# Stacks of query and key terms read back one head-half at a time: 16 DMAs of 8 neighbouring rows for 8 DMAs of 16 spread rows

## The chip, the cores and the metric

One core of one Trainium2 chip runs the whole program. The metric is the time of one execution on the device in microseconds (us), here the median of 3 runs. A kernel's profile comes from one further recorded execution of the same program.

## The reference

Four sequences of 512 tokens, width 128, pass through four blocks of a transformer in turn. The change touches only the first three attentions, whose scores the kernel computes nearly in fp32: cross attention on a context of 154 tokens, causal self attention, cross attention again.

```python
# block L0, and twice in block L1 (self, then cross); 16 heads of 8 features
q = (x   @ wq + bq).reshape(B, 512, 16, 8)
k = (src @ wk + bk).reshape(B, nk,  16, 8)      # src is the context (nk=154) or x (nk=512)
s = einsum('bqhd,bkhd->bhqk', q, k) / sqrt(8)   # causal mask, or pad mask
o = einsum('bhqk,bkhd->bqhd', softmax(s), v)
x = norm(x + o @ wo + bo)
# then: experts (top 2 of 8), two quantized attentions (self, cross), a gated feed-forward,
# an attention with grouped heads of 64, a second gated feed-forward
```

## The kernel before

**Units.** The program is written engine by engine, with semaphores between them. A unit is one sequence in one stage. The exact stage consists of units 0 to 3 (cross attention L0), 4 to 7 (causal self attention, SELF) and 8 to 11 (cross attention, CROSS). Experts (MOE), quantized attentions, feed-forwards and grouped attention follow and are not touched.

**Terms and stacks.** To keep nearly fp32 accuracy with bf16 matmuls, each fp32 query and key is split into three bf16 terms (`split`, on VectorE, which raises `parts_ready`). A score is the sum of eight products of terms, listed in `Q_TERMS` and `K_TERMS` (lines 50 and 51). Contraction over 8 products times 8 features gives 64 rows (`STACK`), so that a pair of heads fills all 128 partitions: one head's products on partitions 0 to 63, the other's on 64 to 127. The heads are held as 8 pairs (`PAIRS`).

**How the stacks are built.** SyncE (SP) does it, in the loop over `EXACT_UNITS` from line 788. For each unit it waits for the three terms of the keys, stores them to DRAM by three DMAs (line 814), does the same for the queries, and then reads both back: `read_keys` (line 793) issues one DMA per product, 8 in all (line 799), and `read_queries` (line 801) issues 8 more (line 803). A DRAM tensor of terms has the shape [16 rows, 3 terms, 8 pairs, tokens]; rows 0 to 7 are the features of the first head of each pair, rows 8 to 15 those of the second. A read of product n copies all 16 rows of one term to partitions n, n+8, n+16, ... n+120:

```python
for n, term in enumerate(Q_TERMS):
    sp.dma_start(q_stack[n::PRODUCTS, u % 2, pairs, :], scratch["q"].ap()[:, term, pairs, :])
```

A read of 512 tokens and 8 pairs moves 8 KB per row, 128 KB in all; a read of context keys (160 columns) moves 40 KB.

**The order on SP.** SP works strictly in program order: three key stores, three query stores, 8 key reads, 8 query reads, each group behind its wait. In unit 4 the key reads stand ahead of the query stores. From unit 2 on the reads of unit u also wait until unit u-2 no longer uses the buffer (`scoresT_ready`), which is when unit u-1 begins; both stacks have two buffers. In unit 0 the query reads are in two sets, the first two pairs (`q_first`) and the other six (`q_stacked`), and the key reads are issued by ScalarE (line 1487) instead. After unit 5 SP clears two DRAM tensors (line 836), after unit 9 it loads the experts' weights (lines 840 to 845).

**Who waits for the stacks.** TensorE, in `scores_exact` (line 1078): ahead of the first score step of unit u it waits for all reads of both stacks (lines 1083 to 1087), and in unit 0 ahead of the second group of heads for `q_stacked` (line 1093). These score steps stand early in TensorE's order: `place_steps` puts the steps of the next unit's first group into the slots of the unit before, beginning 3 slots before its last group. A slot is one block of transposed scores (`scores_transposed`), and TensorE too works strictly in order, so whatever stands behind a waiting step waits with it, the next slots' transposed scores among it. The projections Q and K of the next unit stand one and two slots after the start of a unit. GpSimd waits for `k_stacked` in its item "kt" (line 2167), which copies the last 26 keys of a context.

Of the kernel before, what the change touches and what calls it, by code (L numbers as in the profile page):

```python
# [8 lines left out]
HEADS, HD = 16, 8  # L9
# [39 lines left out]

Q_TERMS = [0, 0, 1, 0, 2, 1, 1, 2]  # L50
K_TERMS = [0, 1, 0, 2, 0, 1, 2, 1]
PRODUCTS = len(Q_TERMS)
STACK = PRODUCTS * HD

# [340 lines left out]
def build(nc, io, out):  # L397
# [3 lines left out]
    with ctx:  # L401
# [83 lines left out]
        def place(area, at):  # L485

            def put(shape, dt=fp32):
# [8 lines left out]
                if len(shape) == 2:  # L496
# [20 lines left out]
        q_stack = put([P, 2, PAIRS, TOKENS], bf16)  # L517
        k_stack_ctx = put([P, 2, PAIRS, P + 32], bf16)
# [67 lines left out]
        scratch = {side: nc.dram_tensor(f"{side}_terms", [2 * HD, 3, PAIRS, TOKENS], bf16)  # L586
                   for side in "qk"}

        k_terms_ctx = nc.dram_tensor("k_terms_ctx", [2 * HD, 3, PAIRS, P + 32], bf16)
# [9 lines left out]
        q_first = sem("q_first")  # L599
# [22 lines left out]
        q_out = sem("q_out")  # L622
        k_out = sem("k_out")
        q_stacked = sem("q_stacked")
        k_stacked = sem("k_stacked")
# [158 lines left out]
        with nc.Block() as block:  # L784

            @block.sync
            def _(sp):
                for u in EXACT_UNITS:
                    width = P + 32 if is_cross(u) else TOKENS
                    keys = (k_stack_ctx if is_cross(u) else k_stack)[:, u % 2, :, :]  # L790
                    k_terms_of = (k_terms_ctx if is_cross(u) else scratch["k"]).ap()

                    def read_keys():
                        sp.wait_ge(k_out, 48 * (u + 1))
                        if u >= 2 and u != SELF * B:

                            sp.wait_ge(scoresT_ready, FIRST_SLOT[u - 1])
                        for n, term in enumerate(K_TERMS):
                            sp.dma_start(keys[n::PRODUCTS, :, :], k_terms_of[:, term, :, :]).then_inc(k_stacked, 16)

                    def read_queries(pairs, stacked):
                        for n, term in enumerate(Q_TERMS):
                            sp.dma_start(q_stack[n::PRODUCTS, u % 2, pairs, :], scratch["q"].ap()[:, term, pairs, :])\
                                .then_inc(stacked, 16)

                    for side in "kq":
                        wide, terms_of = (width, k_terms_of) if side == "k" else (TOKENS, scratch["q"].ap())
                        done, stacked = (k_out, k_stacked) if side == "k" else (q_out, q_stacked)
                        sp.wait_ge(parts_ready, 2 * u + (1 if side == "k" else 2))
                        if u:  # L810
                            sp.wait_ge(stacked, 16 * PRODUCTS * u)

                        for t in range(3):
                            sp.dma_start(terms_of[:, t, :, :].rearrange("r c k -> c r k"), parts[side][:, t, 0:wide])\
                                .then_inc(done, 16)
                        if u == SELF * B and side == "k":

                            read_keys()
                    if u and u != SELF * B:
                        read_keys()  # L820
                    sp.wait_ge(q_out, 48 * (u + 1))
                    if u >= 2:

                        sp.wait_ge(scoresT_ready, FIRST_SLOT[u - 1])
                    if u == 0:

                        read_queries(slice(0, 2), q_first)
                    read_queries(slice(0 if u else 2, PAIRS), q_stacked)
                    if u == 0:
                        for dst, src in [(e_b2[:, :], io["L1_xattn_e_b2"]), (ff_w1[:, :], io["L2_xattn_ff_w1"]),  # L830
                                         (ff_w2[:, :, :], io["L2_xattn_ff_w2"].rearrange("(c p) d -> p c d", p=P))]:
                            sp.dma_start(dst, src).then_inc(ff_in, 16)
                    if u == 5:

                        for g in range(2):
                            sp.dma_start(by_expert[g].ap().rearrange("(n p) d -> p n d", p=P),
                                         zeros[:, :].unsqueeze(1).to_broadcast([P, EXPERT_BLOCKS, D])).then_inc(rows_zeroed, 16)
                    if u == 9:

                        sp.dma_start(e_all[:, :, 0:FF], io["L1_xattn_e_w1"].rearrange("e d f -> d e f")).then_inc(expert_in, 16)  # L840
                        for e in range(EXPERTS):
                            sp.dma_start(e_all[:, e, FF:2 * FF].rearrange("p (c d) -> p c d", d=D),
                                         io["L1_xattn_e_w2"][e].rearrange("(c p) d -> p c d", p=P)).then_inc(expert_in, 16)
                        sp.dma_start(e_all[:, :, 2 * FF:], io["b1_cols"].rearrange("p (e c) -> p e c", c=CH))\
                            .then_inc(expert_in, 16)
# [58 lines left out]
                for i in range(GQ_HEADS // 2 * B):  # L904
                    b, n = i // (GQ_HEADS // 2), i % (GQ_HEADS // 2)
# [19 lines left out]
            def _(pe):  # L925
# [152 lines left out]
                def scores_exact(u, i):  # L1078

                    c, n = exact_steps(u)[i]  # L1080
                    at_step = STEP_BASE[u] + i
                    if i == 0:
                        pe.wait_ge(k_stacked, 16 * PRODUCTS * (u + 1))
                        if u:
                            pe.wait_ge(q_stacked, 16 * PRODUCTS * (u + 1))
                        else:
                            pe.wait_ge(q_first, 16 * PRODUCTS)
                        if stage(u) == L0:
                            pe.wait_ge(pad_ready, u + 1)
                        if is_causal(u):  # L1090
                            pe.wait_ge(masks_ready, 1)
                    if u == 0 and i == PER_GROUP[0]:
                        pe.wait_ge(q_stacked, 16 * PRODUCTS)
                    if at_step >= 2:
                        pe.wait_ge(top_ready, at_step - 1)

                    banks = [(half_rows(s), score[at_step % 2][:, s, :]) for s in range(2)]
                    if is_cross(u):
                        for j in range(2):
                            t, of = 2 * n + j, slice(j * CTX, (j + 1) * CTX)  # L1100
                            for r, bank in banks:
                                ins = nc.tensor.matmul(bank[:, of], q_stack[r, u % 2, c, t * P:(t + 1) * P],
                                                       k_stack_ctx[r, u % 2, c, 0:CTX], start=True, stop=(stage(u) != L0))
                            if stage(u) == L0:
                                for r, bank in banks:
                                    ins = nc.tensor.matmul(bank[:, of], ones_pad[r, :], pad_rows[r, u % 2, :],  # L1106
                                                           start=False, stop=True)
                    else:
                        width = P * (n + 1)
                        for r, bank in banks:  # L1110
                            nc.tensor.matmul(bank[:, 0:width], q_stack[r, u % 2, c, n * P:(n + 1) * P],
                                             k_stack[r, u % 2, c, 0:width], start=True, stop=False)
                        for h in range(2):
                            for r, bank in banks:
                                ins = nc.tensor.matmul(bank[:, width - P:width], unit_halves[r, h, :], causal[r, h, :],
                                                       start=False, stop=(h == 1))
                    ins.then_inc(scores_ready, 1)
# [251 lines left out]
                for i in range(GROUPED * B + 8):  # L1369
# [11 lines left out]
                    for z in range(2):  # L1381
                        n = i - 6 - z
# [12 lines left out]
            def _(act):  # L1395
# [87 lines left out]
                for it in BEFORE[0]:  # L1483
                    item(*it)
                act.wait_ge(k_out, 48)
                for n, term in enumerate(K_TERMS):
                    act.dma_start(k_stack_ctx[n::PRODUCTS, 0, :, :], k_terms_ctx.ap()[:, term, :, :]).then_inc(k_stacked, 16)
                item("tops", 0, 0)
                for w, (u, g, _, pieces) in enumerate(BLOCKS):
                    n = w - FIRST_SLOT[u]  # L1490
# [50 lines left out]
                for i in range(len(QUANT_STEPS)):  # L1541
                    u, t, a, h, heads = quant_step(i)
# [42 lines left out]
                for i in range(GROUPED * B + 8):  # L1585
# [14 lines left out]
                    for z in range(2):  # L1600
                        n = i - 6 - z
# [515 lines left out]
            def _(pool):  # L2117
# [15 lines left out]
                def item(name, u, n=None):  # L2133
# [30 lines left out]
                        ins.then_inc(pad_ready, 1)  # L2164
                        pool.wait_ge(pad_ready, b + 1)
                    elif name == "kt":
                        pool.wait_ge(k_stacked, 16 * PRODUCTS * (u + 1))
                        two = k_stack_ctx[:, u % 2, :, :].rearrange("p (g z) k -> p g z k", z=2)
                        for s in range(2):
                            r = slice(s * STACK, (s + 1) * STACK)  # L2170
# [188 lines left out]
```

## Time and profile before

| | |
|---|---|
| median of 3 runs | 1574.01 us (1567.88 to 1581.58) |
| the profiled execution | 1581.58 us, of which span 1579.7 us |
| TensorE (PE) | 1094.4 us busy, 69% |
| VectorE (DVE) | 1106.9 us busy, 70% |
| ScalarE (ACT) | 894.6 us busy, 57% |
| GpSimd (POOL) | 680.2 us busy, 43% |
| mean granted TensorE clock | 0.821 of full speed |
| the exact stage (units 0 to 11) | about the first 540 us of the span |
| reads of query stacks, line 803 | 104 DMAs |
| reads of key stacks, lines 799 and 1487 | 88 and 8 DMAs |

Busy shares are means over stages with different limits. SPq and ACTq in the profile are SyncE's and ScalarE's DMA-issuing instructions: their duration is the time that the sequencer spends on the issue, not that of the transfer. "Landing" is from the start of an issue to the last byte.

### The profile page before, as it was taken

The numbers are of one execution on the slowest core, as the hardware profiler recorded it, in microseconds if no ns is written. First come the engines' busy times: TensorE is split into PE (matmuls) and PEld (weight loads), VectorE is DVE, ScalarE is ACT, GpSimd is POOL, SyncE is SP. The second block draws the span as 40 slices with busy tenths as digits, with TensorE's granted clock in tenths as the row PEclk, the third lists the DMA queues.
The fourth block names the chain that finished last, engine by engine and source line by source line (L and its number), as shares of the span: only waits on it lengthen the run. The fifth ranks groups of instructions, "written<-read, shape, count | busy, mean of one in ns | idle before, by whom it ended". The sixth has DMA issues, their size and how long they took to land.

```text
span 1579.7 us, 28586 instructions
## 1 busy us (share of the span) xinstructions
PE 1094.4 (69%) x9344; PEld 593.5 (38%) x9344; DVE 1106.9 (70%) x3126; ACT 894.6 (57%) x2546; POOL 680.2 (43%) x1054
## 2 busy tenths in 40 slices
PE   2788888887788797845353545444358778888888
PEld 1333344444333286831120212222235435454545
DVE  2687777777788653579898999877765656666523
ACT  1555445555554464567676797988852344646531
POOL 3321011011011415558888887877750354445310
PEclk9999999999999998975555555555569799999989
DMA  6113142101341112156555576655630121201000
GB/s 194 50 53 89 48 134 74 49 28 49 95 110 49 42 39 84 54 155 120 99 106 102 101 129 110 126 102 107 108 61 14 28 48 35 49 20 44 1 1 27
DMA packets 263827, 115.85 MB, mean 73 GB/s; under 512 B 216056, under 2 KB 252544, under 8 KB 261504
## 3 DMA queue, kind: packets, MB, share of 16 engines
q1 hardware_dynamic: 258720, 107.61, 30.4%
q0 software_dynamic: 2048, 4.20, 0.9%
q10 hardware_dynamic: 2912, 2.22, 0.5%
q8 instruction: 75, 1.23, 0.3%
q14 instruction: 72, 0.59, 0.1%
HBM read 38.80 MB, written 16.45 MB: 35 GB/s over the span
## 4 chain that ended last, share of the span: by engine, by line
PE 34%; POOL 20%; DVE 19%; issue 15%; ACT 9%; DMA 2%; SPq 1%; POOLq 0%; ACTq 0%; DVEq 0%
POOL arena L2261 12%; ACT arena L1555 4%; PE acc L1173 3%; DVE minus_top L1953 2%; POOL inv_total L2250 2%; PE trans L1145 2%; PE misc L995 2%; PE misc L1001 2%; PE trans L1297 2%; ACT arena L1502 2%; PE score L1309 2%; PE score L1311 2%; DVE arena L1720 2%; DVE top_score L2037 1%; PE trans L1151 1%
## 5 line engine op out<-in xcount | busy, mean ns | idle before, releaser
L2261 POOL TENSOR_SCALAR arena<-arena,inv_total 128x512 f16<-128x512 f32 (+1 forms) x512 | 299.9, 586 | 57.3 <-DVE inv_total L2031 16.7
L1953 DVE TENSOR_REDUCE minus_top<-score 128x4 f32<-128x616 f32 (+4 forms) x256 | 200.5, 802 | 97.2 <-PE score L1106 39.9
L2127 POOL TENSOR_TENSOR rstd<-spread,minus_half 128x4 f32<-128x4 f32 x36 | 37.6, 1044 | 497.5 <-DVE spread L1636 422.0
L1555 ACT ACTIVATE arena<-score,minus_top,exp_scale 128x512 f32<-128x512 f32 (+1 forms) x340 | 210.4, 625 | 17.6 <-POOL arena L2261 7.7
L1502 ACT ACTIVATE arena<-trans 128x512 f32<-128x512 f32 x240 | 134.4, 596 | 111.9 <-PE trans L1151 108.7
L1593 ACT ACTIVATE arena<-arena,minus_top 128x154 f32<-128x154 f32 x256 | 105.1, 412 | 129.0 <-DVE minus_top L2096 128.8
L1254 PE MATMUL score<-arena 32*128 32x512 bf16 (+1 forms) x340 | 69.0, 458 | 142.9 <-ACT arena L1555 141.7
L2037 DVE TENSOR_REDUCE top_score<-score 128x2 f32<-128x1024 f32 (+1 forms) x128 | 135.6, 1060 | 0.6 <-PE score L1254 0.5
L2281 POOL TENSOR_TENSOR arena<-arena,inv_total 128x512 f32<-128x512 f32 x64 | 66.5, 1040 | 143.8 <-DVE inv_total L2104 129.9
L1555 ACT ACTIVATE arena<-trans,minus_top,exp_scale 128x154 f32<-128x154 f32 (+1 forms) x172 | 105.5, 620 | 16.5 <-POOL arena L2261 11.9
L2091 DVE CUSTOM_DVE_ANT_0 arena<-score,arena 128x154 f32<-128x154 f32 x256 | 66.0, 314 | 60.8 <-PE score L1334 60.3
L2020 DVE TENSOR_SCALAR arena<-arena 128x1024 bf16<-128x1024 f16 x192 | 103.1, 537 | 5.8 <-DMA arena<-arena 5.6
L1546 ACT ACTIVATE minus_top<-top_score,exp_scale 128x2 f32<-128x2 f32 (+1 forms) x192 | 56.5, 294 | 61.2 <-DVE top_score L2037 60.8
L1254 PEld LDWEIGHTS score<-arena 32*128 32x128 bf16 x340 | 14.3, 102 | 194.1 <-ACT arena L1555 177.0
L1254 PE MATMUL trans<-arena 32*128 32x154 bf16 (+1 forms) x172 | 34.9, 454 | 72.3 <-ACT arena L1555 72.2
L1173 PE MATMUL acc<-arena 128*32 128x512 f32 (+3 forms) x768 | 80.8, 509 | 4.7 <-issue 4.0
L1273 PE MATMUL acc<-arena 128*32 128x128 bf16 x1536 | 59.2, 307 | 27.9 <-DVE oT L2045 15.3
L1520 ACT ACTIVATE arena<-score,arena 128x128 f32<-128x128 f32 x184 | 52.2, 369 | 42.1 <-PE score L1210 42.0
L1502 ACT ACTIVATE arena<-trans,arena 128x512 f32<-128x512 f32 x80 | 52.2, 686 | 28.0 <-PE trans L1151 26.8
L2037 DVE TENSOR_REDUCE top_score<-trans 128x2 f32<-128x1024 f32 (+1 forms) x64 | 67.4, 1053 | 0.0
L1555 ACT ACTIVATION_READ_ACCUMULATOR arena<-score,minus_top,exp_scale 128x1 f32 x340 | 66.6, 196 | 0.0
L1151 PE MATMUL trans<-arena 64*128 64x512 bf16 (+3 forms) x384 | 63.7, 328 | 0.0
(282 smaller groups left out, 2823.8 us busy)
## 6 DMA issues: line engine op xcount, KB each, us to landing
arena<-q_terms SPq DMA_DIRECT2D x88, 128.0 KB, 2.9
late<-arena SPq DMA_DIRECT2D x128, 64.0 KB, 2.0
q_terms<-arena SPq DMA_DIRECT2D x36, 128.0 KB
late<-k_terms SPq DMA_DIRECT2D x32, 128.0 KB, 2.9
arena<-arena SPq DMA_TRANSPOSE x192, 3.0
by_expert<-zeros SPq DMA_DIRECT2D x2, 1472.0 KB, 9.8
arena<-by_expert SPq DMA_DIRECT2D x10, 256.0 KB, 3.0
from_expert<-arena SPq DMA_DIRECT2D x10, 256.0 KB, 2.4
```

The source lines that it names most:

```text
L1151: ins = nc.tensor.matmul(to, ones[r, j, :], top_rows[r, g % 2, q0:TOKENS], start=False, stop=True)
L1173: ins = nc.tensor.matmul(acc[32 * j:32 * j + 32, q0:TOKENS], v_cols[:, k, 4 * g + j, :], src, start=(b % half == 0 and k == 0), stop=(last ...
L1254: ins = nc.tensor.matmul(quant_score[i % 3][:, j, z * n:(z + 1) * n], qT_codes[r:r + 32, u % 2, t * P:(t + 1) * P], k4_codes[r:r + 32, u % ...
L1502: nc.scalar.activation(expT[w % SLOTS], trans[w % 2][:, :], ACT.Exp, bias=bias)\
L1555: ins = nc.scalar.activation(probs[:, i % 3, j, of], quant_score[i % 3][:, j, of], ACT.Exp, bias=minus_top[:, at_col:at_col + 1], scale=ex ...
L1593: ins = nc.scalar.activation(gq_exp_p[:, i % 3, h, :], shifted[:, i % 3, h, :], ACT.Exp, bias=minus_top[:, at_col:at_col + 1], accum_out=t ...
L1953: nc.vector.tensor_reduce(dst, src, axis=AX.X, op=ALU.max, negate=True).then_inc(top_ready, 1)
L2020: nc.vector.tensor_scalar(pT_codes[:, of, :, :].rearrange("p k q -> p (k q)"), pT_raised[:, of, :, :].rearrange("p k q -> p (k q)"), -HALF ...
L2037: nc.vector.tensor_reduce(of_step(top_score, i), src, axis=AX.X, op=ALU.max, negate=True).then_inc(quant_top, 1)
L2091: ins = nc.vector.tensor_tensor_reduce(out=shifted[:, i % 3, h, :], in0=score[i % 2][:, odd, z * CTX:(z + 1) * CTX], in1=mask_add[:, b % 2 ...
L2261: ins = nc.gpsimd.tensor_scalar(codes[:, (i - 1) % CODE_SOURCES, j, to], probs[:, (i - 1) % 3, j, of], inv_total[:, at_col:at_col + 1], HA ...
L2281: nc.gpsimd.tensor_tensor(gq_p[:, v % 2, :, :], gq_exp_p[:, v % 3, :, 0:P], inv.to_broadcast([P, 4, P]), ALU.mult)
```

## The change

Every read of a stack is cut in two, one for each half of the 128 partitions (one head of each pair). A read now copies 8 rows of a term to 8 neighbouring partitions: product n of half s lands on partitions 64s+8n to 64s+8n+7. Within a half the 64 rows stand in another order than before, the same for queries and keys, so the scores are the same sums. Each stack takes 16 reads where it took 8; `q_first`, `q_stacked` and `k_stacked` are awaited at twice the count. Bytes, stores, waits and the order of everything else stay.

```diff
-                        for n, term in enumerate(K_TERMS):
-                            sp.dma_start(keys[n::PRODUCTS, :, :], k_terms_of[:, term, :, :]).then_inc(k_stacked, 16)
+                        for s in range(2):
+                            for n, term in enumerate(K_TERMS):
+                                r = slice(s * STACK + n * HD, s * STACK + (n + 1) * HD)
+                                sp.dma_start(keys[r, :, :], k_terms_of[s * HD:(s + 1) * HD, term, :, :])\
+                                    .then_inc(k_stacked, 16)
...
-                        for n, term in enumerate(Q_TERMS):
-                            sp.dma_start(q_stack[n::PRODUCTS, u % 2, pairs, :], scratch["q"].ap()[:, term, pairs, :])\
-                                .then_inc(stacked, 16)
+                        for s in range(2):
+                            for n, term in enumerate(Q_TERMS):
+                                r = slice(s * STACK + n * HD, s * STACK + (n + 1) * HD)
+                                sp.dma_start(q_stack[r, u % 2, pairs, :], scratch["q"].ap()[s * HD:(s + 1) * HD, term, pairs, :])\
+                                    .then_inc(stacked, 16)
...
-                        pe.wait_ge(k_stacked, 16 * PRODUCTS * (u + 1))
+                        pe.wait_ge(k_stacked, 32 * len(K_TERMS) * (u + 1))
...
-                for n, term in enumerate(K_TERMS):
-                    act.dma_start(k_stack_ctx[n::PRODUCTS, 0, :, :], k_terms_ctx.ap()[:, term, :, :]).then_inc(k_stacked, 16)
+                for s in range(2):
+                    for n, term in enumerate(K_TERMS):
+                        r = slice(s * STACK + n * HD, s * STACK + (n + 1) * HD)
+                        act.dma_start(k_stack_ctx[r, 0, :, :], k_terms_ctx.ap()[s * HD:(s + 1) * HD, term, :, :])\
+                            .then_inc(k_stacked, 16)
```

SP's order in units 0 and 1 before. `q_terms` and `k_terms_ctx` are the DRAM tensors of terms, `arena` is the on-chip area that holds the stacks; the sizes are rows by elements of bf16:

```order
L814 DMA k_terms_ctx<-arena 8x16x160 x3
L814 DMA q_terms<-arena 8x16x512 x3
L803 DMA arena<-q_terms 16x1024 x8
L803 DMA arena<-q_terms 16x3072 x8
L832 DMA e_b<-in_L_xattn_e_b 8x128
L832 DMA ff_w<-in_L_xattn_ff_w 128x1024
L832 DMA ff_w<-in_L_xattn_ff_w 128x4x128
L814 DMA k_terms_ctx<-arena 8x16x160 x3
L814 DMA q_terms<-arena 8x16x512 x3
L799 DMA arena<-k_terms_ctx 16x1280 x8
L803 DMA arena<-q_terms 16x4096 x8
```

The same place of the changed kernel:

```order
L818 DMA k_terms_ctx<-arena 8x16x160 x3
L818 DMA q_terms<-arena 8x16x512 x3
L807 DMA arena<-q_terms 8x1024 x16
L807 DMA arena<-q_terms 8x3072 x16
L836 DMA e_b<-in_L_xattn_e_b 8x128
L836 DMA ff_w<-in_L_xattn_ff_w 128x1024
L836 DMA ff_w<-in_L_xattn_ff_w 128x4x128
L818 DMA k_terms_ctx<-arena 8x16x160 x3
L818 DMA q_terms<-arena 8x16x512 x3
L800 DMA arena<-k_terms_ctx 8x1280 x16
L807 DMA arena<-q_terms 8x4096 x16
```

Nothing changed its place; each run of 8 reads became a run of 16 with half the rows. ScalarE's queue has the one such run of unit 0, here before and, in the second fence, in the changed kernel:

```order
L1429 ACTIVATE arena<-misc 128x512 x2
L1487 DMA arena<-k_terms_ctx 16x1280 x8
L1443 COPY arena<-misc 128x512
L1502 ACTIVATE arena<-trans,arena 128x512
L1407 COPY ctxT<-misc 128x154
```

```order
L1433 ACTIVATE arena<-misc 128x512 x2
L1493 DMA arena<-k_terms_ctx 8x1280 x16
L1447 COPY arena<-misc 128x512
L1509 ACTIVATE arena<-trans,arena 128x512
L1411 COPY ctxT<-misc 128x154
```

Behind the reads stands the copy of the first maxima (`item("tops", 0, 0)`), which needs the scores made from these stacks.

## Rows read from the trace of the kernel before

**Rows 1.** Busy time by stretch, units 1 to 3 (us; x is instructions).

```profile
core 0: us, PE busy (x) PEld busy (x) DVE busy (x) ACT busy (x) POOL busy (x), PEclk, DMA share, GB/s
60.00:170.00 110.00, 93.51 (x779) 40.53 (x778) 80.67 (x184) 57.56 (x96) 23.12 (x42) 0.97 0.24 70
```

**Rows 2.** DMA issues by line: ns of one issue, min/median/max; landing of L803.

```profile
L803 SPq DMA_DIRECT2D arena<-q_terms x104: 477/589/1176, 25.4 to 492.9; - x104
...
DMA to landing us min/median/max: 2.0/2.8/3.4
...
L814 SPq DMA_DIRECT2D q_terms<-arena x36: 570/571/720, 20.5 to 482.6; - x36
...
L853 SPq DMA_DIRECT2D arena<-by_expert x12: 359/360/507, 542.2 to 648.0; - x12
```

**Rows 3.** The chain that ended last, unit 0: start, us, what.

```profile
25.40 0.57 SPq L803
...
29.79 2.14 DMA arena<-q_terms
```

**Rows 4.** SP's queue in order of time, the query reads of eight units: start, us.

```profile
58.32 5.60 SPq L803 DMA_DIRECT2D arena<-q_terms  x8
...
89.48 4.95 SPq L803 DMA_DIRECT2D arena<-q_terms  x8
...
124.81 4.96 SPq L803 DMA_DIRECT2D arena<-q_terms  x8
...
159.36 4.94 SPq L803 DMA_DIRECT2D arena<-q_terms  x8
...
258.75 4.96 SPq L803 DMA_DIRECT2D arena<-q_terms  x8
...
422.10 4.96 SPq L803 DMA_DIRECT2D arena<-q_terms  x8
...
453.12 4.95 SPq L803 DMA_DIRECT2D arena<-q_terms  x8
...
488.28 5.16 SPq L803 DMA_DIRECT2D arena<-q_terms  x8
```

**Rows 5.** TensorE in order of time, first use of stacks: unit 0's second group, units 1-4, 6, 9-11.

```profile
39.05 0.34 PE L1102 MATMUL score<-arena 64*128 64x154 bf16 x2
...
66.12 0.31 PE L1102 MATMUL score<-arena 64*128 64x154 bf16 x2 [3.50 <-issue]
...
101.20 0.23 PE L1102 MATMUL score<-arena 64*128 64x154 bf16 x2
...
137.32 0.23 PE L1102 MATMUL score<-arena 64*128 64x154 bf16 x2
...
171.93 0.38 PE L1111 MATMUL score<-late,arena 64*128 64x512 bf16 x2
...
285.25 0.38 PE L1111 MATMUL score<-late,arena 64*128 64x512 bf16 x2
...
430.99 0.30 PE L1102 MATMUL score<-arena 64*128 64x154 bf16 x4
...
462.93 0.30 PE L1102 MATMUL score<-arena 64*128 64x154 bf16 x4
...
500.93 0.31 PE L1102 MATMUL score<-arena 64*128 64x154 bf16 x4
```

**Rows 6.** Busy time by stretch, columns as in rows 1: the wait of unit 1 and after.

```profile
62.00:66.00 4.00, 0.61 (x5) 0.12 (x4) 0.36 (x2) 1.81 (x3) 3.31 (x9) 1.00 0.46 135
66.00:70.00 4.00, 3.73 (x33) 1.87 (x35) 1.50 (x2) 1.27 (x2) 2.24 (x5) 0.57 0.00 0
```

**Rows 7.** DMA queues, 136 to 140 us, three key stores: packets, MB, share of 16 engines.

```profile
q1 hardware_dynamic: 408, 0.39, 31.5%
```

**Rows 8.** DMA queues, 315 to 322 us, query reads, columns as in rows 7.

```profile
q1 hardware_dynamic: 311, 1.24, 60.0%
```

**Rows 9.** DMA queues, 1266 to 1300 us, reads of 32 neighbouring rows (line 914).

```profile
q1 hardware_dynamic: 1152, 1.57, 19.8%
```

More of the change, by code:

```diff
@@ L51 @@
 K_TERMS = [0, 1, 0, 2, 0, 1, 2, 1]
-PRODUCTS = len(Q_TERMS)
-STACK = PRODUCTS * HD
+STACK = len(Q_TERMS) * HD
 STAGES = 9
@@ L797, in read_keys @@
                             sp.wait_ge(scoresT_ready, FIRST_SLOT[u - 1])
-                        for n, term in enumerate(K_TERMS):
-                            sp.dma_start(keys[n::PRODUCTS, :, :], k_terms_of[:, term, :, :]).then_inc(k_stacked, 16)
-                    def read_queries(pairs, stacked):
-                        for n, term in enumerate(Q_TERMS):
-                            sp.dma_start(q_stack[n::PRODUCTS, u % 2, pairs, :], scratch["q"].ap()[:, term, pairs, :])\
-                                .then_inc(stacked, 16)
+                        for s in range(2):
[3 more added lines that the diff above has]
+                                    .then_inc(k_stacked, 16)
+                    def read_queries(pairs, stacked):
+                        for s in range(2):
[3 more added lines that the diff above has]
+                                    .then_inc(stacked, 16)
                     for side in "kq":
                         wide, terms_of = (width, k_terms_of) if side == "k" else (TOKENS, scratch["q"].ap())
-                        done, stacked = (k_out, k_stacked) if side == "k" else (q_out, q_stacked)
+                        terms, done, stacked = (K_TERMS, k_out, k_stacked) if side == "k" else (Q_TERMS, q_out, q_stacked)
                         sp.wait_ge(parts_ready, 2 * u + (1 if side == "k" else 2))
                         if u:
-                            sp.wait_ge(stacked, 16 * PRODUCTS * u)
+                            sp.wait_ge(stacked, 16 * 2 * len(terms) * u)
                         for t in range(3):
@@ L1082, in scores_exact @@
                     if i == 0:
-                        pe.wait_ge(k_stacked, 16 * PRODUCTS * (u + 1))
+                        pe.wait_ge(k_stacked, 32 * len(K_TERMS) * (u + 1))
                         if u:
-                            pe.wait_ge(q_stacked, 16 * PRODUCTS * (u + 1))
+                            pe.wait_ge(q_stacked, 32 * len(Q_TERMS) * (u + 1))
                         else:
-                            pe.wait_ge(q_first, 16 * PRODUCTS)
+                            pe.wait_ge(q_first, 32 * len(Q_TERMS))
                         if stage(u) == L0:
@@ L1092, in scores_exact @@
                     if u == 0 and i == PER_GROUP[0]:
-                        pe.wait_ge(q_stacked, 16 * PRODUCTS)
+                        pe.wait_ge(q_stacked, 32 * len(Q_TERMS))
                     if at_step >= 2:
@@ L2166, in item @@
                     elif name == "kt":
-                        pool.wait_ge(k_stacked, 16 * PRODUCTS * (u + 1))
+                        pool.wait_ge(k_stacked, 32 * len(K_TERMS) * (u + 1))
                         two = k_stack_ctx[:, u % 2, :, :].rearrange("p (g z) k -> p g z k", z=2)
```

## The prediction

> **What bounds the kernel now.** I read the page first (its shares by engine, then its slices), then busy time by stretch, the DMA issues by line, the chain that ended last, and SP's queue beside TensorE in order of time. The exact stage is the first third of the span and the only place that the change touches. There TensorE leads: of 110 us in units 1 to 3 it is busy 93.5, VectorE 80.7, at nearly full clock [rows 1]. So TensorE's order is the path, and what counts is when it has to stand.
>
> Two things make it stand for a stack today. In unit 0 the chain runs through SP: eight issues of the first query reads from 25.40 us, the last at 29.79, landed 2.14 later, and only then the first score [rows 3]. In unit 1 TensorE idles 3.50 us ahead of the first use [rows 5]; the row blames "issue", but the query reads end their issue at 63.92, and the last one (started 0.59 earlier) lands some 2.8 after its start, at 66.1 [rows 2, 4]. That is the moment at which TensorE goes on, 66.12. All other units have their stacks in time. The question is therefore how much slack each has, and how much later its reads are now.
>
> **The pitch of the reads.** A read costs SP 589 ns [rows 2], and from the first to the eighth start of unit 0 pass 29.79 - 25.40 = 4.39 us, seven pitches of 0.63 [rows 3]. Eight reads of 8 KB per row later on take 4.95 us [rows 4], the same pitch. The reader is to see that this is issue time: a store, of another shape, takes 571 ns [rows 2].
>
> **What one half-size read costs.** The trace has none with 8 rows. From below: line 853 is issued in 360 ns [rows 2], so issue is not one fixed time for every DMA. From above: 0.63 as today, or more if the transfer itself becomes the limit. The nearest row is the store of line 814, which has an outer count of 8: its three DMAs have 384 data packets of 1 KB and 24 small ones [rows 7], 8 per DMA, where the eight query reads of [rows 8] have about 151 packets of 8 KB and 160 small ones, 16 per DMA. I read the small ones as one closing packet per DMA engine that takes part, so an outer count of 8 means 8 engines. It costs 571 ns all the same. I take 0.63 for the new pitch: eight more reads are 5.0 us more of SP's time.
>
> The transfer stays beneath it if a packet keeps its time. One engine still carries one row of 8 KB per DMA; the row of the query reads gives 0.60 x 16 x 7 us = 67 us for 151 packets, 0.44 us each [rows 8], under the pitch of 0.63. Landing I leave at 2.8 us. The eight engines then do twice the work, the other eight none, and nobody notices.
>
> **Unit 0.** The first scores come 5.0 us later. Then 16 more reads follow for the other pairs: the last starts at 25.40 + 31 x 0.63 = 44.9 and lands near 47.3 (2.4 us, between the 2.14 of [rows 3] and the 2.8 of [rows 2]). The second group needs it and begins at 39.05 today [rows 5]: **+8.3 us**, the 5.0 included. ScalarE's 16 key reads run beside SP's and end before these; the copy behind them waits for scores anyway, and costs nothing.
>
> **Units 1 to 11.** In every cross unit SP issues 8 more key reads and 8 more query reads in a row: the last query read lands 10.0 us later. Slack is first use minus landing, and landing is the end of the query reads in [rows 4] - 0.59 + 2.8; first uses are in [rows 5].
>
> - Unit 1: slack 0, it waits already. **+10.0**.
> - Unit 2: 94.43 + 2.2 = 96.6 against 101.20, slack 4.6. **+5.4**.
> - Unit 3: 132.0 against 137.32, slack 5.3. **+4.7**.
> - Unit 4: 166.5 against 171.93, slack 5.4; its key reads stand ahead of the query stores, which wait for VectorE, so that only +5.0 counts. **0**.
> - Units 5 to 8: unit 6 stands for them, 265.9 against 285.25, slack 19; its reads have landed long before their use. **0**.
> - Unit 9: 429.3 against 430.99, slack 1.7. **+8.3**.
> - Unit 10: 460.3 against 462.93, slack 2.6. **+7.4**.
> - Unit 11: 495.6 against 500.93, slack 5.3. **+4.7**.
>
> Together 8.3 + 10.0 + 5.4 + 4.7 + 8.3 + 7.4 + 4.7 = 48.8 us. A wait shifts all that follows, the projections of the next unit too, so slacks stay and delays add up. What stands behind the waiting step on TensorE are the transposed scores of the next slots and the sums of values; ScalarE's exponentials and VectorE's maxima wait for those, and nothing there can run ahead.
>
> **The clock behind a wait.** After the 3.50 us in unit 1 the granted clock averages 0.57 over the next 4 us, at 3.73 us of busy time, against 1.00 before [rows 6]: TensorE spends part of the stretch at the 1.2 GHz level. At full clock that work is some 2.2 us; I count 1.5 us lost per wait. Five units get a wait of over 4 us that they did not have (2, 3, 9, 10, 11): 7.5 us. Against this stands that a drained VectorE has no backlog afterwards, which I put at 1 us in all.
>
> **The sum.** 48.8 + 7.5 - 1 = 55 us. The profiled execution took 1581.6 us and would take 1637; it was the slowest of the three runs, so from the median of 1574 I say 1629 us. Issue times and slacks do not depend on which run it is.
>
> **Rival A, the transfer becomes the limit.** The sixteen rows of a read are now eight neighbours, and half the engines write close together. For: reads of 32 neighbouring rows (line 914) move 2 KB packets in 0.198 x 16 x 34 us / 767 = 0.14 us each [rows 9], 14.6 GB/s per engine, against 18.4 for 8 KB packets to spread rows [rows 8]. If a group of neighbours had a rate in proportion to its size, 8 of them would take a quarter of 16 x 14.6 = 234 GB/s, 58 GB/s: 64 KB in 1.12 us. That decides from the point where a packet lasts longer than the pitch of 0.63. Against: the eight engines of a store move 384 KB in 0.315 x 4 x 16 = 20.2 us of engine time, 19.5 GB/s each, 156 together, from sixteen neighbours each [rows 7]. Price: a set of 16 wide reads takes 17.9 us, 7.9 more than in my sum, while context keys (20 KB per read, 0.35 us) stay beneath the pitch. Unit 0 11.7 (six pairs only), units 1 to 3 17.9, 13.3, 12.6, unit 4 7.5, units 5 to 7 with both stacks wide 25.8 - 19 to 20 each, 19 together, unit 8 0, units 9 to 11 16.2, 15.3, 12.6: 126, and with ten waits' clock 141 us, 1715 us in all.
>
> Of this the Trainium skill has a rule, "SBUF — State Buffer", section "Door 1: The DMA port swizzle": a transfer's bandwidth goes by how many of 16 ports its partitions reach, at about 27 GB/s a port, and four neighbouring partitions share one. By it eight neighbours reach two ports, and 64 KB take an estimated 1.2 us. The trace agrees only in part: the same table would put the stores' eight engines, if they run in step, on four ports and 109 GB/s, and the row has 156 [rows 7]; no row here shows writes to so few partitions.
>
> **Rival B, half the engines cost half the issue.** SP's time for a read may go with the packets that it hands out, and 0.36 us for line 853 shows that less than 0.59 is possible [rows 2]. From a pitch of 0.31 down, 16 reads take no longer than 8, and each brings half the bytes: landing 2.0 for 2.8 us [rows 2] would give 0.8 us back at each of the two waits of today. That is 1572 us, not slower. Against it: 571 ns for the store with 8 engines [rows 2], and line 853's issues stand apart while these come back to back.
>
> **Rival C, the waits are partly hidden.** If VectorE is what really paces units 2, 3 and 9 to 11 (80.7 of 110 us busy with a chain of its own [rows 1]), it works off what it owes while TensorE stands, and each new wait costs perhaps half. Then about 28 us remain of 55: 1602 us.
>
> **How the numbers follow.** My sum, with 1612 to 1645 about it: 0.55. Rival A 0.27, as one row speaks for it and one against. Rival C 0.10. Rival B 0.08, of which a quarter is a real gain; this kernel can be told from no change at about 1%, 16 us. So faster 0.02, within 1% 0.06, slower 0.92. For 8 times in 10 the range has to hold my sum, C and most of A: 1598 to 1725. What is left out is B and the upper end of A. The likeliest case's own range is 1612 to 1645.
>
> **What would show it.** Right: the reads of unit 1 in SP's queue take 10 us per stack of 16 and their issue stays near 589 ns; small packets are 8 per read; the first score comes at 37 us and not 32, the second group at 47; TensorE waits some 5 us at the first step of units 2 and 3 and 5 to 8 us in 9 to 11, nothing in 5 to 8; the stretch from 540 us on is as long as before. Wrong: landing that grows along a run of 16 reads, packets of 8 KB over 0.6 us, or waits in units 5 to 7 (rival A); issues of 0.3 to 0.4 us (B); waits of the size foreseen, but the exact stage longer by far less (C). An end of the exact stage before 570 us or after 610 us means that a term is missing.

## The result and the profile after

The changed kernel takes 1618.71 us in the median of 4 runs (1611.79 to 1622.45), the kernel before 1577.8 us in runs beside it: a ratio of 1.0274, 95% interval 1.0226 to 1.0323, some 43 us slower. The profiled execution took 1629.24 us, of which 1627.4 us are the span, 47.7 more than before. The forecast was 1629 us and +55: sign and rough size came out. Its reasons did not, and the errors in them are the subject of what follows.

DMA issues by line, changed kernel (columns as in [rows 2]; the first number of the range of starts is where unit 0 begins):

```profile
L807 SPq DMA_DIRECT2D arena<-q_terms x208: 263/295/1356, 25.7 to 532.4; - x104
```

The half-size read costs 295 ns and not 589 [rows 2]. Twice as many of them are issued in nearly the same time, as SP's queue in order of time shows (columns as in [rows 4]; units 1 to 4, then 9 to 11):

```profile
64.72 7.07 SPq L807 DMA_DIRECT2D arena<-q_terms  x16
...
98.64 5.36 SPq L807 DMA_DIRECT2D arena<-q_terms  x16
...
139.04 5.36 SPq L807 DMA_DIRECT2D arena<-q_terms  x16
...
175.42 5.39 SPq L807 DMA_DIRECT2D arena<-q_terms  x16
...
442.26 5.36 SPq L807 DMA_DIRECT2D arena<-q_terms  x16
...
448.12 19.53 SPq L846 DMA_DIRECT2D late<-in_L_xattn_e_w  x8
...
483.95 5.33 SPq L807 DMA_DIRECT2D arena<-q_terms  x16
...
527.29 5.37 SPq L807 DMA_DIRECT2D arena<-q_terms  x16
```

Sixteen query reads take 5.36 us where eight took 4.95 [rows 4]. And yet TensorE waits. Its first uses of the stacks, in the same units as [rows 5]:

```profile
43.21 0.31 PE L1106 MATMUL score<-arena 64*128 64x154 bf16 x2 [3.29 <-DMA arena<-q_terms]
...
75.05 0.31 PE L1106 MATMUL score<-arena 64*128 64x154 bf16 x2 [6.41 <-issue]
...
114.20 0.31 PE L1106 MATMUL score<-arena 64*128 64x154 bf16 x2 [3.91 <-issue]
...
154.85 0.31 PE L1106 MATMUL score<-arena 64*128 64x154 bf16 x2 [3.68 <-issue]
...
191.28 0.61 PE L1115 MATMUL score<-late,arena 64*128 64x512 bf16 x2 [2.89 <-issue]
...
305.15 0.38 PE L1115 MATMUL score<-late,arena 64*128 64x512 bf16 x2
...
460.50 0.44 PE L1106 MATMUL score<-arena 64*128 64x154 bf16 x4 [7.31 <-issue]
...
499.73 0.44 PE L1106 MATMUL score<-arena 64*128 64x154 bf16 x4 [6.70 <-issue]
...
542.37 0.31 PE L1106 MATMUL score<-arena 64*128 64x154 bf16 x4 [4.65 <-issue]
```

In unit 2 the issue is over at 104.0 us and the scores begin at 114.20: ten microseconds in which SP issues nothing, and at the end of which TensorE stands for 3.91. The time lies between the issue and the landing, where the forecast had put 2.8. The chain of unit 0 says the same in one row: the last of its 32 reads is issued at 36.33, earlier than the 44.9 of the forecast, and lands 6.83 us later, not 2.4.

```profile
35.99 0.29 SPq L807
36.33 6.83 DMA arena<-q_terms
```

The DMA queues show what these DMAs do there. First the whole query set of unit 4, which stands alone: kernel before, 159 to 167 us, then the changed kernel, 175 to 190 us. "DMA" is the mean busy share of 16 engines in tenths in 40 slices of the stretch; a packet's whole time is counted in the slice in which it starts, so in short slices the digits show starts, and a 0 is not an idle engine. The last columns are packets, MB and that share as a whole.

```profile
DMA  0000000096019808959715736849229940030000
...
q1 hardware_dynamic: 257, 1.05, 43.5%
```

```profile
DMA  0005838090474709047190924709047470904700
...
q1 hardware_dynamic: 256, 1.05, 45.9%
```

Both sets are 128 data packets of 8 KB. Before: 0.435 x 8 us x 16 / 128 = 0.44 us each. After: 0.459 x 15 x 16 / 128 = 0.86 us each, on 8 engines, so 16 reads take 14 us. A closer look at 176 to 180 us, in slices of 0.1 us, shows how:

```profile
DMA  0009003900009990000090990000090990000090
```

The packets start together, in a beat that settles at some 0.87 us, with no start between: the eight engines run in step. (The first two bursts, 176.3 and 176.7, are followed sooner, after 0.4 and 0.5 us.) The query set of unit 6 has the same DMAs and another picture (280 to 284 us, same scale):

```profile
DMA  4642774266264444464462644464447426462644
...
q1 hardware_dynamic: 176, 0.72, 51.1%
```

Here a start comes in every slice, 8 engines are busy (51% of 16), and a packet takes 0.511 x 4 x 16 / 88 = 0.37 us (0.72 MB are 88 packets). Same rows, same engines, less than half the time. The wide sets of units 1, 6 and 7 are as quick (about 0.4 us), unit 5 lies between (0.6), the others are slow like unit 4.

What differs is seen at the ends of the sets. Each engine carries one packet of every read, so the last starts tell whether the engines are on the same read. Unit 4 from 187 us, unit 6 from 284, unit 1 from 71, slices of 0.1 us:

```profile
DMA  0990000090900000090900000000000000000000
```

```profile
DMA  4644626464264726444640422220020000000000
```

```profile
DMA  9640942295047704770490009000600000000000
```

In unit 4 the eight last packets start within 0.3 us, so the engines are on one read. In unit 6 the starts thin out over more than a microsecond, some three packets: the engines are reads apart. In unit 1 packets do start in bursts, 0.36 to 0.4 us apart, but the last two bursts hold only some of the engines (five and three packets); there too they are on different reads. So it is not a common start that goes with the slow packet, but engines that are on one read, and thus on the same eight neighbouring rows. "In step" means this from here on. (In the slow set of unit 10 a single engine is a read behind: its last packet starts at 498.2, the others' by 497.4.)

### The profile page after: what moved, and what is told of

It reads as the page before. It is cut to its first block, busy times and chain, and to the rows that moved or that the text cites. A ratio compares the mean times of both kernels' runs of the same rounds, so it can differ in the third digit from the quotient of the medians.

```text
span 1627.4 us, 28786 instructions
## 1 busy us (share of the span) xinstructions
PE 1109.7 (68%) x9344; PEld 600.2 (37%) x9344; DVE 1109.3 (68%) x3126; ACT 895.0 (55%) x2546; POOL 681.6 (42%) x1054
## 4 chain that ended last, share of the span: by engine, by line
PE 35%; POOL 19%; issue 17%; DVE 15%; ACT 10%; DMA 2%; SPq 1%; POOLq 0%; another core or an unknown queue 0%; ACTq 0%; DVEq 0%
POOL arena L2268 10%; ACT arena L1562 5%; PE acc L1177 3%; PE trans L1149 2%; POOL inv_total L2257 2%; PE misc L999 2%; PE misc L1005 2%; PE trans L1301 2%; ACT arena L1509 2%; POOL arena L2215 2%; PE score L1313 2%; PE score L1315 2%; PE trans L1155 2%; PE acc L1175 1%; DVE arena L1727 1%
## 5 line engine op out<-in xcount | busy, mean ns | idle before, releaser
L2268 POOL TENSOR_SCALAR arena<-arena,inv_total 128x512 f16<-128x512 f32 (+1 forms) x512 | 302.6, 591 | 55.8 <-DVE inv_total L2038 15.4
L1106 PE MATMUL score<-arena 64*128 64x154 bf16 x512 | 45.7, 248 | 54.0 <-issue 32.7
L1447 ACT COPY arena<-misc 128x512 bf16<-128x512 bf16 x48 | 28.1, 586 | 70.1 <-PE misc L989 67.3
```

Source lines behind the costliest of these rows:

```text
L2268: ins = nc.gpsimd.tensor_scalar(codes[:, (i - 1) % CODE_SOURCES, j, to], probs[:, (i - 1) % 3, j, of], inv_total[:, at_col:at_col + 1], HA ...
```

## The experiments

Ratios are to the kernel before on the same chip, with 95% intervals. "Packet" is worked out as above from the query set of unit 4. What I wanted to know: is it where the rows land, how many engines carry them, or how fast they are issued; and does lateness in the units of the forecast account for the time.

**Where the rows land: steps of 4, 8 and 2.** Three kernels, each one line away from the changed one at its three places.

```diff
-r = slice(s * STACK + n * HD, s * STACK + (n + 1) * HD)                            # changed kernel: neighbours
+r = slice(s * STACK + 32 * (n // 4) + n % 4, s * STACK + 32 * (n // 4) + 32, 4)     # e1: step 4
+r = slice(s * STACK + n, (s + 1) * STACK, HD)                                      # e2: step 8
+r = slice(s * STACK + 16 * (n // 2) + n % 2, s * STACK + 16 * (n // 2) + 16, 2)     # e9: step 2
```

> Each of the 16 half reads goes to 8 partitions 4 apart instead of 8 neighbours; number, size, order and engines of the DMAs stay those of the changed kernel. Theory P (where the eight rows land sets the rate): packets of 8 KB fall from about 0.88 us to 0.35 to 0.45, a wide set of 16 is out and landed in 7 to 9 us from its first issue, and the kernel is back within 0.6% of before (ratio 0.995 to 1.006). Theory E (half the DMA engines carry everything, so each is slower): packets stay near 0.88 us and the ratio stays 1.02 to 1.03. Issue stays near 295 ns in both.

> Each half read goes to 8 partitions 8 apart within its half, the layout of before, in 16 DMAs. Theory P with an engine's rate falling as its rows crowd: between e1 and the changed kernel, packets 0.45 to 0.6 us, a wide set 9 to 11 us, ratio 1.003 to 1.015. Theory E: as the changed kernel, 0.88 us and 1.02 to 1.03.

> The changed kernel with the 8 rows of a half read on every second partition of 16: two of the eight engines write to each group of four neighbours instead of four. It settles two things. Issue: if any step between partitions costs SP the longer issue (steps of 4 and 8 took 603 and 543 ns, neighbours 295), it is 540 to 600 ns, sets take 9 to 10 us and the ratio is 1.028 to 1.040; if it depends on how far the rows reach, 300 to 450 ns. Packets: with two engines to a group 0.40 to 0.50 us in unit 4's queries against 0.86 with four; if neighbours were not what slows them, 0.80 to 0.90. With quick issue and quick packets together the ratio would be 0.998 to 1.010.

Measured: 1.0369 (1.0325 to 1.0412), 1.0306 (1.0249 to 1.0363) and 1.0365 (1.0326 to 1.0405). All three are as slow as the changed kernel or slower, so by their ratios theory P had lost, and e1 and e2 missed theirs. The rows say otherwise. Issues by line and the unit 4 set of e1, then the issues of e2 and e9:

```profile
L807 SPq DMA_DIRECT2D arena<-q_terms x208: 602/603/1506, 26.3 to 550.7; - x104
...
q1 hardware_dynamic: 256, 1.05, 26.0%
```

```profile
L807 SPq DMA_DIRECT2D arena<-q_terms x208: 542/543/1289, 25.2 to 539.9; - x104
```

```profile
L807 SPq DMA_DIRECT2D arena<-q_terms x208: 602/603/1562, 26.7 to 552.6; - x104
```

The packets are quick again: 0.260 x 13 x 16 / 128 = 0.42 us in e1, 0.45 in e2 and e9, with the same eight engines as in the changed kernel. Theory E, half the engines being slower, is out. But the issue went up to 543 to 603 ns, for the same number of rows, bytes and DMAs. Eight neighbouring partitions are issued in 295 ns, a step of 2, 4 or 8 between them costs 540 to 600. I had expected 295 in e1, and with it ratios near 1 in e1 and e2; that was wrong. (e9, planned with this known, came out as its first case.) So these kernels lose by SP's time what they gain in transfer. Theory P is not shown by this alone: the slow issue also keeps reads from queueing, which is taken up below.

They also make a fair test of the forecast's table of slacks, because they do what it assumed: 16 reads at 0.65 (e1) or 0.59 us (e2), packets beneath that. The table with these pitches gives 53.5 + 6.5 = 60 us for e1 and 40.2 + 6.5 = 47 for e2; measured are 58 and 48 (3.69% and 3.06% of 1580). One slack in it was read from a wrong row, that of unit 11 (it is shown below, in the table of units); with it put right the table alone gives 55.8 and 42.5 at the first use of unit 11, and the traces have 553.30 and 542.62 against 498.58, 54.7 and 44.0.

**Is it the slack?** The kernel before, with the changed kernel's reads in units 5 to 8 alone.

```diff
+SPLIT = range(5, 9)
...
+if u in SPLIT:
+    for s in range(2): ...          # 16 reads of 8 neighbouring rows
+else:
+    for n, term in enumerate(K_TERMS): ...   # as before
```

> The kernel before, with the 16 neighbouring half reads in units 5 to 8 alone. If slack is what decides, they are hidden: unit 6's last query read lands some 18 us later than before against a slack of 19, ratio 0.997 to 1.004, no wait of TensorE at the first step of units 5 to 8. If the longer transfers cost through something else (contention, the clearing DMAs behind unit 5), the ratio is 1.007 or more.

Measured: 0.9983 (0.9956 to 1.001). Four of twelve units with the split reads cost nothing. TensorE's first use in units 6 and 7 in e3:

```profile
286.21 0.38 PE L1129 MATMUL score<-late,arena 64*128 64x512 bf16 x2
...
341.91 0.38 PE L1129 MATMUL score<-late,arena 64*128 64x512 bf16 x2
```

The first stands 0.96 us after its place in [rows 5], and units 5, 7 and 8 are shifted by the same 0.95 (341.91 is 340.96 in the kernel before), as unit 4 is already, so that none of them waited. It is a weaker test than planned: measured from there, the last packet of unit 6's queries ends only 2.3 us later than before (268.72 for 265.44), not 18, as its set was a quick one; units 5, 7 and 8 are 6 to 9 us later (unit 7: 331.42 for 321.36), each with 10 us or more to spare. So lateness within the slack is shown to be free up to 9 us.

**Fewer rows per read.**

```diff
-for s in range(2):
+for s, h in ((0, 0), (0, 1), (1, 0), (1, 1)):
...
-r = slice(s * STACK + n * HD, s * STACK + (n + 1) * HD)
+r = slice(s * STACK + n * HD + 4 * h, s * STACK + n * HD + 4 * h + 4)
...    # the rows read and the awaited counts go along
```

> Each read is cut once more: 4 neighbouring rows, 32 DMAs per stack. Theory P (four neighbours share one way in, so it stays four engines to a way): packets stay 0.8 to 1.2 us, one DMA after the other, a wide set takes 26 to 38 us, slack is gone in units 5 to 7 too, and the ratio is 1.10 to 1.18. Theory E (an engine's own rate): packets 0.44 us or less, a wide set 12 to 15 us, ratio 1.02 to 1.04. Issue, if it goes with the rows: 150 ns; if 295 ns is a floor: 295, 11 us a set.

Measured: 1.0498 (1.0452 to 1.0544); issue 295 ns, so that is a floor and 32 reads need 10.7 us; packets 0.38 us (20.0% of 15 us from 200 us on). I had expected 0.8 or more of theory P, and it missed by half. The ratio lies between the two ranges: a cross unit's 64 reads now need 21.5 us of issue where 16 took 10. The start of unit 4's set in e4 (200 to 204 us, slices of 0.1 us) shows why the miss does not speak for theory E:

```profile
DMA  0000090000800000990000008008501201213240
```

The first reads start in bursts, all four engines together, 0.5 to 0.75 us apart; after 3 us the bursts are gone and starts are spread. Here the engines fell out of step by themselves. Why they do it here and not in the changed kernel's unit 4 I cannot say. Nor do these bursts show 0.87 us, though four engines write to four neighbours in both kernels. The changed kernel's set needed two reads too until its beat had settled, so e4 neither bears theory P out nor refutes it for engines in step.

**Is it the step, or the queue?** From here on theory S says that engines in step which write to neighbouring rows take turns; theory Q that a packet lasts longer when reads are issued faster than they are moved, wherever they go. The strided kernels, e9 among them, do not separate these, as their slow issue leaves no queue. Two kernels were meant to.

```diff
-for n, term in enumerate(Q_TERMS):
+for n, term in [(n, Q_TERMS[n]) for n in (0, 4, 1, 5, 2, 6, 3, 7)]:    # e5, written out; keys alike
```

```diff
+for _ in range(6):
+    sp.wait_ge(q_out, 48 * (u + 1))       # e6: fulfilled already; SP's keys alike, with k_out
 sp.dma_start(q_stack[r, u % 2, pairs, :], ...)
```

> The changed kernel with the products of each half read in the order 0, 4, 1, 5, 2, 6, 3, 7, so that every second read goes to partitions 32 further on than the one ahead of it. By now the changed kernel's wide sets show two kinds: most have all eight packets of a read ending together every 0.87 us, in units 1, 6 and 7 the packets are spread in time and take some 0.45 to 0.5 us. Theory S (engines in step that write to four neighbouring rows take turns): sets in step stay at 0.87 us; if partitions 32 apart share a way in, the sets out of step become slower (over 0.6 us). Theory Q (a packet takes longer when more reads are queued than are being moved, wherever they go): nothing changes, and the kinds stay mixed.

> The changed kernel with six waits that are already fulfilled ahead of each read on SP, so that the pitch of the reads to 8 neighbours rises from 0.34 to about 0.6 us. Theory S: every read starts its eight packets together, they take turns, 0.8 to 0.9 us each, the queue grows anyway, wide sets still take 14 us and the ratio is 1.027 to 1.037. Theory Q: with nothing queued a packet takes 0.42 to 0.47 us as in the strided variants, wide sets 10 us, 1.025 to 1.035. The packet's time decides, not the ratio.

e5, one execution, took 1640.91 us. Its unit 4 set, in step, has packets of 0.97 us, a little over the 0.86; the set of unit 6, which was out of step at 0.37, is slower too now: from 299.82 us on (20 us, the last of its keys and its queries) its queue reads

```profile
q1 hardware_dynamic: 366, 1.47, 41.6%
```

which is 0.416 x 20 x 16 / 180 = 0.74 us. Unit 1, quick in the changed kernel, is slow as well, and TensorE waits 14.90 us for it instead of 6.41:

```profile
85.69 0.31 PE L1110 MATMUL score<-arena 64*128 64x154 bf16 x2 [14.90 <-issue]
```

Engines, rows, bytes and pitch are those of the changed kernel; only the order differs. It fits theory S with partitions 32 apart sharing a way in, and theory Q has no reason for it. One unit would prove little, as the state of a set changes between kernels by itself: unit 7's reads take 0.40 us in the changed kernel (40.5% of 12 us from 333 us on, 1.58 MB) and 0.62 in e3 (45.7% of 18 us from 314 us on, 1.73 MB), in the same order. It is one execution, and repeated runs of it are missing.

e6 came out at 1.0381 (1.0321 to 1.044). Six waits brought the pitch only to 0.48 us, not to 0.6. That still is longer than the 0.42 to 0.45 us that a packet takes where nothing disturbs it, so no queue should form. In e6 it forms all the same, in step, as the row of 191 to 195 us shows (slices of 0.1 us):

```profile
DMA  9900009990000009990000009990000009990000
```

Bursts every 0.8 to 0.9 us; the whole set gives 0.89 us a packet (44.3% of 16 us). Theory S foretold this, but for all wide sets, and unit 6's goes at 0.44 us (36.7% of 11 us from 295 us on, 1.21 MB). With so small a margin in pitch it is no proof alone. What speaks most against theory Q is in the changed kernel itself: the sets of units 4 and 6 there have nearly the same pitch (0.34 and 0.36 us) and queue alike, and differ in whether the engines are on one read. Theory S fits that, e5 and e6; how the engines come to be on one read or reads apart stays open, and so does why a set's first two reads are quick.

**Sixteen neighbours.** The kernel before with one subscript of each read changed. Product n lands on partitions 16n to 16n+15, so the two heads' rows mix and the scores are other numbers; work and bytes are the same.

```diff
-sp.dma_start(q_stack[n::PRODUCTS, u % 2, pairs, :], scratch["q"].ap()[:, term, pairs, :])
+sp.dma_start(q_stack[16 * n:16 * n + 16, u % 2, pairs, :], scratch["q"].ap()[:, term, pairs, :])    # keys alike
```

> The kernel before with one thing changed: a read of 16 rows goes to 16 neighbouring partitions (product n on 16n to 16n+15) instead of 16 partitions 8 apart. Heads then mix within a half, so the scores are other numbers; all instructions and bytes are the same. If the issue time goes with the step between partitions (295 ns for neighbours, 540 to 600 for steps of 4 and 8), a set of 8 is issued in 2.7 us instead of 5.0. Theory S or Q: packets 0.8 to 0.9 us, a wide set takes 7 us of transfer, the last read lands about 2 us later than before, ratio 1.002 to 1.010. If the engines get out of step: 0.45 us, a set in 4 us, ratio 0.990 to 0.999.

Measured: 0.9998 (0.9969 to 1.0028). Issues and landing by line:

```profile
L803 SPq DMA_DIRECT2D arena<-q_terms x104: 303/420/1543, 27.6 to 493.9; - x104
...
DMA to landing us min/median/max: 1.7/5.4/9.1
```

Issue is quicker (420 ns against 589), packets take 0.93 us (82.3% of 9 us), landing 5.4 us where it was 2.8 [rows 2]. Eight reads instead of sixteen keep this from hurting: what the issue gives the transfer takes. The ratio lies just under the 1.002 to 1.010 expected, with an interval that reaches into it.

**A version meant to beat both.** Products are reordered so that terms rise in runs, and the DRAM layout makes a run one read of up to 24 neighbouring rows.

```diff
-Q_TERMS = [0, 0, 1, 0, 2, 1, 1, 2]
-K_TERMS = [0, 1, 0, 2, 0, 1, 2, 1]
+Q_TERMS = [0, 1, 2, 0, 1, 2, 0, 1]
+K_TERMS = [0, 0, 1, 2, 1, 0, 1, 2]
...
-[2 * HD, 3, PAIRS, TOKENS]
+[PAIRS, 2, 3, HD, TOKENS]
...
+for s, r, terms in runs(Q_TERMS):
+    sp.dma_start(q_stack[r, u % 2, pairs, :],
+                 scratch["q"].ap()[pairs, s, terms, :, :].rearrange("c t d k -> (t d) c k"))
...    # keys, stores and awaited counts go along
```

> A version meant to be better: products are put in an order in which the terms rise in runs (queries 0 1 2, 0 1 2, 0 1; keys 0, 0 1 2, 1, 0 1 2), and the terms lie in DRAM so that a run is one read of 8, 16 or 24 rows to as many neighbouring partitions. A unit then takes 8 key and 6 query reads in place of 8 and 8, each issued in about 0.3 us; packets become 1 KB (320 B for context keys). Issue of a unit's reads falls from 10 to 4.7 us. If transfer stays beneath that: units 0 and 1 gain 3 to 6 us, ratio 0.992 to 0.998. If neighbouring rows slow it as in the changed kernel: 1.00 to 1.02.

Measured: 0.9985 (0.9956 to 1.0014), not told from before. SP issues a unit's queries in 2.5 us instead of 4.95, but the 1 KB packets take 0.087 us each (69.6% of 8 us for 1 MB), 12 GB/s, against 0.44 for 8 KB before. In unit 0 the gain is there: the first scores begin at 29.30 us and not 32.02, 2.7 us earlier. At the first use of unit 11 1.3 us of it are left (497.26 for 498.58), too little for these runs to show. The rest of what issue gave went into the transfer once more.

## Why the prediction was right, and where it was not

**The outcome.** 1618.7 us lies in the range and near the 1629 of the forecast, within the 1612 to 1645 of the likeliest case, and the sign is right. That case did not occur all the same: its core was a pitch of 0.63 us for reads whose transfer stays beneath. Two steps of it failed, in opposite directions, and a row was misread.

- **"I take 0.63 for the new pitch."** It is 0.34. The nearest row that I chose, the store of line 814 with an outer count of 8, was near in the number of engines, but what decides for a read is the step between partitions: e1, e2 and e9 show 543 to 603 ns with a step, the changed kernel 295 without. The bound from below, line 853 at 360 ns, writes all 128 neighbouring partitions and was the better row.
- **"The transfer stays beneath it if a packet keeps its time."** It does not keep it: 0.86 us for 0.44. Rival A named this mechanism and gave 1.12 us. It was right about what happens and about the point of decision, too high in size: a set takes 16 x 0.86 = 14 us where it had 17.9, with rival B's quick issue under it, and the waits that it had in units 5 to 7 did not come.
- **"Unit 11: 495.6 against 500.93, slack 5.3."** The row at 500.93 in [rows 5] is unit 11's second step. Its first use stands 2.35 us earlier:

```profile
498.58 0.30 PE L1102 MATMUL score<-arena 64*128 64x154 bf16 x4
```

  The slack was 3.0, and by the forecast's own rule the term is +7.0 and the sum of the table 51.1.

So the result is rival A's transfer together with rival B's issue, a mixture that no case of mine was. The 16 reads of a wide set end after 14 us of transfer that begins at once, instead of 10 us of issue. From the first key store to the last query packet it is then 7 to 10 us more than before in units 2, 3 and 9 to 11 (unit 2: 25.2 us, from 87.73 to 112.88, for 17.2), where I had 10: the near agreement is a coincidence of errors, and so luck.

**The table of units,** foreseen and measured (growth of the first use over [rows 5], unit by unit):

| unit | foreseen | measured |
|---|---|---|
| 0, second group | 8.3 | 4.2 |
| 1 | 10.0 | 4.8 |
| 2 | 5.4 | 4.1 |
| 3 | 4.7 | 4.5 |
| 4 | 0 | 1.8 |
| 5 to 8 | 0 | 1.0 |
| 9 | 8.3 | 9.1 |
| 10 | 7.4 | 7.3 |
| 11 | 4.7 (7.0 with the right row) | 7.0 |

The measured growths add up to 43.8 us. Unit 0 moves less data per read (2 and 6 KB per row) and unit 1's set happened to be out of step, so both gained from the quick issue; unit 0's first scores came 0.66 us later and not 5.0. Unit 9 is over its neighbours probably because the experts' weights stand right behind its queries and share the engines: that run of 8 loads is issued in 19.53 us instead of 11.52. The slacks themselves held, but for unit 11's: e1 and e2 come out within 2 us of the table, e3 shows the hidden units.

**The clock behind a wait.** Right in kind. The stretch after the wait of unit 2, busy time by stretch, columns as in [rows 1]:

```profile
110.00:114.00 4.00, 0.29 (x4) 0.00 (x0) 2.21 (x6) 1.60 (x3) 2.54 (x3) 0.81 0.31 45
114.00:118.00 4.00, 3.80 (x27) 2.23 (x27) 1.42 (x2) 1.27 (x2) 3.35 (x10) 0.50 0.00 0
```

The granted clock is 0.50, the 1.2 GHz level, in the four microseconds behind the wait, also in units 3, 9 and 10. But in this kernel it needs no term of 1.5 us per wait: the table's measured growths include it, and the slack of the following unit takes part of it back. Between unit 11's first use and SP's first read of experts' rows another 2.2 us appear (that read starts at 588.22 after 542.20, 46.0 in all), and after it 1.7. What causes the 2.2, clock or work of VectorE put off by the wait, I did not separate.

**Rival C** is out: the waits are not half hidden. The 19.4 us gathered by the first use of unit 4 are still there, at 20.4, after four units without a wait.

**Neighbours and ports.** The Trainium skill, "SBUF — State Buffer", section "Door 1: The DMA port swizzle", says that bandwidth goes by the ports reached, four neighbours to a port and partitions 32 apart on the same one, some 27 GB/s each. The traces agree in kind: engines that are on one read of neighbours are slow, e5's order, which puts reads 32 apart behind each other, slows the sets, and steps of 2, 4 and 8 are not slowed at the pitch that they had. In size they do not: eight neighbours in step take 64 KB in 0.86 us, 76 GB/s on its two ports, sixteen (e7) 128 KB in 0.93, 142 GB/s on four, so 35 to 38 GB/s a port; and engines out of step move 64 KB per 0.37 us to the same rows. The last fits with engines that are reads apart, as the ends of the sets show them: they write to different groups of rows at a time. That these are different ports is a reading of mine and not shown.

## What to carry to other kernels

A DMA has two prices, the issue on its queue and the packets on its engines, and a change of its destination pattern can move both in opposite directions: read both in the trace before trusting that their sum stayed. Rows spread over partitions cost the queue more here, and the engines less, than neighbouring rows; which one matters is told by comparing the pitch of the issues with the time of one packet. And a table of slacks per stage, first use minus landing, was the part of the forecast that held best; it is worth making first, as it also says where nothing can be lost, and worth counting the steps of a unit for, so that the row taken is the first use and not the second.

## What the runs showed of the hardware that I had not expected

- SP's issue of a DMA takes 295 ns for 4 or 8 neighbouring partitions, 420 (at least 303) for 16, and 543 to 603 ns for 8 or 16 partitions at a step of 2, 4 or 8. From 4 to 8 neighbours nothing changes; 16 cost 125 ns more than 8, and at a step of 8 46 more.
- Eight engines that write 8 KB each to eight neighbouring partitions need 0.86 us when all are on the same read (unit 4), and 0.37 us when they are reads apart (unit 6). Which state a set falls into changed from unit to unit of one execution, and for unit 7 between two kernels.
- In unit 4 four engines lose the step within 3 us (e4), while eight keep it through a set of 14 us (the changed kernel).
